# Pair attention on one core: extension of turned chunks by a GpSimd transfer, shift-20 products for eight steps at once, two folded pairs a round

## What was changed

The change has four parts. (1) From chunk 3 on the extension of a turned chunk is no VectorE copy any more but a transfer from SBUF to SBUF that GpSimd issues once the chunk is turned: 128 partitions x 16 duos x 80 bytes, which is 2,048 pieces. A chunk is turned 10 steps ahead of its first product instead of 6, and the products wait for the transfer's semaphore. (2) Where products are made four steps at a time, shift 20 is multiplied for all eight steps of a chunk in one instruction, behind the first half of its first four steps; it waits until TensorE has used the ring's places of all eight. (3) Two pairs of steps a round are folded, beginning at steps 12 and 20, instead of one at 16. (4) The steps without a plain score move with them (12 and 20 instead of 13).

```diff
--- before.py
+++ after.py
@@ -154,6 +154,7 @@
         slots_filled = sem("slots_filled")
         slots_emptied = sem("slots_emptied")
         xt_ready = sem("xt_ready")
+        rest_copied = [sem(f"rest_copied{s}") for s in range(2)]
         scaled_ready = sem("scaled_ready")
         gram_stored = [sem(f"gram_stored{s}") for s in range(2)]
         gram_loaded = sem("gram_loaded")
@@ -190,7 +191,8 @@
         inner_counts = {}
         made = 0
         for first, steps in group_at.items():
-            extra = 1 if steps > 1 or first % 2 == 0 else 0
+            whole_chunk = steps == CHUNK_STEPS // 2
+            extra = 1 if (first % CHUNK_STEPS == 0 if whole_chunk else steps > 1 or first % 2 == 0) else 0
             for s in range(first, first + steps):
                 inner_counts[s, 0] = made + 1 + extra
                 inner_counts[s, 1] = made + 2 + extra
@@ -200,13 +202,13 @@
             return inner_counts[s, half]
 
 
-        FOLD_AT = [16]
+        FOLD_AT = [12, 20]
         FOLD_ROUND = 1
         FOLD_ADD_AT = 8
         FOLD_SCORE_AT = 5
         folded = [r * ROUND_STEPS + at for r in range(FOLD_ROUND, ROUNDS) for at in FOLD_AT]
         fold_of = {t + part: (t, part) for t in folded for part in range(2)}
-        SCORE_GAPS = (13,)
+        SCORE_GAPS = (12, 20)
         plain = [s for s in range(STEPS) if s not in fold_of]
         scores_between, scores_behind, scored = {}, {}, []
         for s in range(STEPS + 1):
@@ -228,14 +230,15 @@
             return sum(s < r * ROUND_STEPS for s in scored)
 
 
-        TURN_AT = -6
+        TURN_AT = -10
+        COPY_FROM = 3
         SPREAD_AT = -2
         GRAM_AT = -3
 
         gram_after = {n * CHUNK_STEPS + GRAM_AT: n for n in range(2, CHUNKS)}
         gram_after.update({3: 0, 7: 1})
-        turn_after = {n * CHUNK_STEPS + TURN_AT: n for n in range(2, CHUNKS)}
-        turn_after[4] = 1
+        turn_after = {n * CHUNK_STEPS + TURN_AT: n for n in range(COPY_FROM, CHUNKS)}
+        turn_after.update({4: 1, 10: 2})
         spread_after = {n * CHUNK_STEPS + SPREAD_AT: n for n in range(1, CHUNKS)}
 
 
@@ -387,6 +390,11 @@
                 at = QUAD - 1 + quadrant % 2
                 nc.gpsimd.tensor_copy(sign_window[rows, at:at + 1], columns[rows, 3 * QUAD:3 * QUAD + 1]).then_inc(
                     windows_ready, 1)
+
+            for n in range(COPY_FROM, CHUNKS):
+                pool.wait_ge(x_turned, n + 2)
+                whole = xt[n % XT_RING][:, :].rearrange("p (d f) -> p d f", f=EXT)
+                pool.dma_start(whole[:, :, FIELDS:EXT], whole[:, :, 0:SPAN]).then_inc(rest_copied[n % 2], 16)
 
         @block.tensor
         def _(pe):
@@ -632,6 +640,7 @@
                     dve.wait_ge(x_loaded[n % 2], 64 * (n // 2 + 1))
                 if n >= XT_RING:
                     dve.wait_ge(slots_filled, count_to("gram", n - XT_RING))
+                    dve.wait_ge(inner_ready, inner_to((n - XT_RING + 1) * CHUNK_STEPS - 1, 1))
                 duos = slice(first * BLOCK // FIELDS, last * BLOCK // FIELDS)
                 whole = xt[n % XT_RING][:, :].rearrange("p (d f) -> p d f", f=EXT)
                 nc.vector.transpose(whole[:, duos, 0:FIELDS],
@@ -647,6 +656,8 @@
             def scale_rows(n):
                 if n == 1:
                     dve.wait_ge(wl_ready, 1)
+                if n >= COPY_FROM:
+                    dve.wait_ge(x_turned, n + 2)
                 if n >= SCALED_RING:
                     dve.wait_ge(slots_filled, count_to("gram", n - SCALED_RING))
                 whole = xt[n % XT_RING][:, :].rearrange("p (d f) -> p d f", f=EXT)
@@ -674,15 +685,21 @@
                     dve.wait_ge(xt_ready, 1)
                 elif s == FIRST_DUOS // STEP_DUOS:
                     dve.wait_ge(rest_extended, 1)
+                elif in_chunk == 0 and n < COPY_FROM:
+                    dve.wait_ge(xt_ready, n + 1)
                 elif in_chunk == 0:
-                    dve.wait_ge(xt_ready, n + 1)
+                    dve.wait_ge(rest_copied[n % 2], 16 * ((n - COPY_FROM) // 2 + 1))
                 if s >= INNER_RING:
                     dve.wait_ge(slots_filled, count_to("layer", s + steps - 1 - INNER_RING, 1))
                 to = (s % INNER_RING) * STEP
                 at = in_chunk * STEP_DUOS * EXT
                 for half in range(2):
                     shifts_to_19(to, at, steps * STEP_DUOS, xt[n % XT_RING], half)
-                    if half == 0 and (steps > 1 or s % 2 == 0):
+                    if half == 0 and steps == CHUNK_STEPS // 2:
+                        if in_chunk == 0:
+                            dve.wait_ge(slots_filled, count_to("layer", s + CHUNK_STEPS - 1 - INNER_RING, 1))
+                            shift_20(to, at, CHUNK_DUOS, xt[n % XT_RING])
+                    elif half == 0 and (steps > 1 or s % 2 == 0):
 
                         shift_20(to, at, max(steps, 2) * STEP_DUOS, xt[n % XT_RING])
 
@@ -772,7 +789,8 @@
                 if s in turn_after:
                     turn(turn_after[s], 0, BLOCKS)
                 if s in spread_after:
-                    extend(spread_after[s], 0, CHUNK_DUOS)
+                    if spread_after[s] < COPY_FROM:
+                        extend(spread_after[s], 0, CHUNK_DUOS)
                     scale_rows(spread_after[s])
                 r, after = s // ROUND_STEPS - 1, s % ROUND_STEPS
                 if r >= 0:
```

## The program it belongs to

```python
# r_x: (2048, 40, 64) float32; W1 (64, 64), b1 (64), W2 (1, 64), b2 (1), Wl (1, 64), bl (1)
ROW, COL = np.triu_indices(40, k=1)            # 780 pairs of fields
p, q = x[:, ROW, :], x[:, COL, :]
inner = p * q                                  # (2048, 780, 64)
h = relu(einsum('bpe,he->bph', inner, W1) + b1)
logits = einsum('bph,oh->bpo', h, W2) + b2
attn = softmax(logits, axis=1)                 # over the 780 pairs
pooled = sum(inner * attn, axis=1)
y = pooled @ Wl.T + bl
```

## The kernel as it stood

| | |
|---|---|
| time, median of 3 runs (range) | 1078.07 us (1077.74 to 1078.3) |
| profiled execution: its time, its span | 1078.68 us, 1076.9 us |
| TensorE (PE) busy | 1068.5 us, 99% |
| VectorE (DVE) busy, instructions | 1032.9 us, 96%, 791 |
| VectorE, durations of all its groups added up | about 1089 us |
| ScalarE (ACT) busy | 945.6 us, 88% |
| GpSimd (POOL) busy | 17.4 us, all in the first 60 us |
| chain that ended last | TensorE 96%, VectorE 3% |
| VectorE idle before the folding addition (L708), before the round's maximum (L693) | 13.3 us, 9.1 us in all |
| DMA | 304,448 packets, 51.28 MB; queue q1 takes 24.9% of the 16 engines' time |
| DMA from issue to landing: a chunk's rows of x, the gram matrices | 2.4 us, 3.7 us |
| granted clock of TensorE | 0.997 |

### Profiler output for the unedited kernel

The page is one execution under the profiler, slowest core; times in us unless marked ns, Lnnn a source line. Parts: engine busy times, 40 slices in busy tenths (PEclk is TensorE's granted clock), DMA queues, the critical chain, the costliest instruction groups (busy, mean ns, idle before and its releaser), DMA issues.

```text
span 1076.9 us, 61911 instructions
## 1 busy us (share of the span) xinstructions
PE 1068.5 (99%) x28470; PEld 527.8 (49%) x28470; DVE 1032.9 (96%) x791; ACT 945.6 (88%) x1188; POOL 17.4 (2%) x25
## 2 busy tenths in 40 slices
PE   9999999999999999999999999999999999999997
PEld 4544444444444544445445544455444444554455
DVE  8999999999999999999999999999999999999993
ACT  6889898898988989889898998989889898898986
POOL 5100000000000000000000000000000000000000
PEclk9999999999999999999999999999999999999998
DMA  4231312313213222132222322223231322313201
GB/s 63 43 71 29 70 30 37 74 31 67 44 27 70 36 63 42 29 68 44 56 40 32 66 43 61 37 33 67 40 67 31 69 34 37 74 27 70 31 13 39
DMA packets 304448, 51.28 MB, mean 48 GB/s; under 512 B 300096, under 2 KB 300096, under 8 KB 304192
## 3 DMA queue, kind: packets, MB, share of 16 engines
q1 hardware_dynamic: 302688, 47.16, 24.9%
q10 hardware_dynamic: 1504, 0.17, 0.1%
HBM read 34.16 MB, written 13.12 MB: 44 GB/s over the span
## 4 chain that ended last, share of the span: by engine, by line
PE 96%; DVE 3%; ACT 0%; issue 0%; POOL 0%; POOLq 0%; ACTq 0%; DVEq 0%
PE slot L446 58%; PE logit_bank L473 29%; PE slot L409 4%; PE slot L427 4%; DVE inner L664 2%; PE logit_bank L482 0%; ACT hidden L543 0%; PE slot L510 0%; DVE xt L637 0%; DVE weighted L738 0%; DVE inner L657 0%; DVE x_scaled L653 0%; ACT weight L562 0%; DVE xt L645 0%; DVE exp_bias L728 0%
## 5 line engine op out<-in xcount | busy, mean ns | idle before, releaser
L543 ACT ACTIVATE hidden<-slot,b_col 128x780 f32<-128x780 f32 x963 | 821.1, 910 | 92.1 <-PE slot L446 91.7
L664 DVE TENSOR_TENSOR inner<-xt 128x3040 f32<-128x3040 f32 (+2 forms) x276 | 849.4, 3080 | 0.8 <-ACT xt L578 0.3
L446 PE MATMUL slot<-inner,w_turned 64*32 64x390 f32 x15424 | 737.9, 488 | 0.5 <-DVE inner L664 0.4
L446 PEld LDWEIGHTS slot<-inner,w_turned 64*32 64x32 f32 x15424 | 298.5, 107 | 310.7 <-issue 253.4
L473 PE MATMUL logit_bank<-hidden,w_window 64*32 64x390 f32 x7712 | 420.4, 487 | 0.2 <-ACT hidden L540 0.2
L473 PEld LDWEIGHTS logit_bank<-hidden,w_window 64*32 64x32 f32 x7712 | 152.0, 105 | 165.5 <-ACT hidden L543 69.3
L409 PEld LDWEIGHTS slot<-xt,x_scaled 64*40 64x40 f32 x4096 | 45.8, 117 | 41.7 <-issue 40.8
L528 ACT COPY gram_rows<-slot 128x640 f32<-128x640 f32 x64 | 44.3, 693 | 19.2 <-PE slot L409 18.9
L543 ACT ACTIVATE hidden<-slot,columns 128x780 f32<-128x780 f32 x60 | 51.4, 907 | 7.6 <-PE slot L427 7.6
L637 DVE STREAM_TRANSPOSE xt<-x_rows 128x640 f32<-128x640 f32 (+1 forms) x65 | 53.7, 827 | 2.5 <-DMA x_rows<-in_r_x 2.5
L409 PE MATMUL slot<-xt,x_scaled 64*40 64x40 f32 x4096 | 53.6, 205 | 0.7 <-issue 0.4
(11 more groups left out here) (56 smaller groups left out, 80.9 us busy)
## 6 DMA issues: line engine op xcount, KB each, us to landing
x_rows<-in_r_x SPq DMA_DIRECT2D x252, 80.0 KB, 2.4
gram<-gram_dram SPq DMA_DIRECT2D x32, 400.0 KB, 3.7
gram_dram<-gram_rows SPq DMA_DIRECT2D x512, 12.5 KB
gram_dram<-gram_rows SPq DMA_DIRECT2D x256, 25.0 KB
x_rows<-in_r_x ACTq DMA_DIRECT2D x2, 60.0 KB, 2.2
x_rows<-in_r_x SPq DMA_DIRECT2D x2, 60.0 KB, 2.8
x_rows<-in_r_x SPq DMA_DIRECT2D x2, 20.0 KB, 1.7
x_rows<-in_r_x ACTq DMA_DIRECT2D x2, 20.0 KB, 2.1
```

What stands on the lines that cost most here:

```text
L446: last = nc.tensor.matmul(banks[to:to + QUAD, ab * BANK:ab * BANK + HALF], w1_turned[rows, part * QUAD:(part + 1) * QUAD], inner[rows, at: ...
L543: nc.scalar.activation(hidden[s % RING][:, half * PAIRS:(half + 1) * PAIRS].rearrange("p (a n) -> p a n", a=2), banks_of("layer", s, half) ...
L664: nc.vector.tensor_tensor(window_view(inner, to + half * HALF, [[PAIRS, duos], [SPAN, SHIFTS], [1, SPAN]]), window_view(fields, at + half ...
```

## Timing with the edit

Run time went up by 0.66%.

The changed kernel takes 1085.67 us (1083.43 to 1088.73, 4 runs) beside 1078.18 us (1077.74 to 1079.18, 4 runs) for the kernel before: the ratio is 1.0066, with a 95% interval of 1.0053 to 1.008. It is 0.7% slower, where 0.9% faster was forecast.

A forecast was written before the change was run, and what follows sets the result against it. TensorE was taken to bound the kernel: 1078.1 us less 9.8 (15 scores of 0.66 us) gave 1068.3, plus a little for VectorE's thinner lead: 1068.8 us, expected between 1067 and 1074.

The forecast's parts named there:

- TensorE bounds the kernel, and only what shortens its work can shorten the kernel: From 673 to 940 us: TensorE busy without a gap, 66.7 us a round; VectorE busy 64.7, with 2.0 us to spare.
- A score costs TensorE 0.66 us, so a second pair saves 0.66 us a round: A plain TensorE step of 1.97 us is three equal bundles, one a score; one score less in 15 rounds saves 9.8 us.
- On that path lies one thing, the second folded pair: On TensorE's path only the second folded pair counts, 9.8 us; a little was added for VectorE's thinner lead, 1068.3 to 1068.8.
- The transfer's wait is hidden: The GpSimd transfer has three large groups of VectorE products, over 13 us, to land in; other transfers need 2 to 4 us.
- The way to the other side that was named: GpSimd transfer slows VectorE by 0.8 us a chunk, 3.2 a round; kernel some 25 us slower, near 1103; slower had chance 0.09.
- VectorE's terms: Per round: addition +1.84 us, four extensions gone -1.29, shift-20 products merged -0.67; net about +0.4, VectorE 65.1 beside TensorE's 66.0.

## Review

### Why the prediction was wrong: two terms of TensorE's time

**The main cause.** The forecast was 1068.8 us, 9.8 us won by a second folded pair (two steps that share one score) in each of 15 rounds. The kernel takes 1085.67 us against 1078.18. Two things made that. The second pair wins next to nothing, because ScalarE's relus bound the steps that lose their score. And TensorE, which has no slack, runs dry of instructions more often: leaving out the new transfer took 4.2 to 4.8 us off the kernel, and leaving out the second pair 2 to 2.6 us, net of what it wins. In the undisturbed rounds the change wins 0.16 us, 2.2 us in fourteen; the delays above the shortest round grow from 0.9 to 9.4 us, and the first round is 0.7 us longer.

**"TensorE bounds the kernel, and only what shortens its work can shorten the kernel": half right.** It is 99% busy before and after, and VectorE kept up: it waits for ScalarE 21.8 us in all before its additions and maxima, about as before (22.4). But in a variant of the changed kernel that left TensorE's work as it was and cut ScalarE's relus around the pairs to half their columns, the time fell by 10.7 us. (The reading of 66.7 us a round was a quarter of 267 us; a round of the kernel before takes 66.17 us. The sum didn't use it.)

**"A score costs TensorE 0.66 us, so a second pair saves 0.66 us a round": this step failed.** A score's length was right, its worth was not. A step without a score needs 1.31 us of TensorE but 1.66 us of ScalarE, whose relu of 128x780 comes every 0.83 us when nothing holds it up. By the relus' starts the steps without a score take 1.60 us. In the changed kernel without its transfer, cutting the relus around the pairs to half their columns brought those steps to 1.31 us, the shortest round from 65.98 to 65.31 us, and the kernel from 1081.41 to 1070.71 us. That leaves an estimate of 66.62 us for a round without any pair: the one pair before (a round of 66.17 us) saved 0.45 us, the two after (65.98 us without the transfer) 0.64 us together. The second pair thus added 0.19 us a round instead of 0.66, as one of the old pair's two steps without a score had a gram matrix in it, in which the relus fit. The profile before told of the limit: the relu's mean was 910 ns and ScalarE was 88% busy; over one step of 1.97 us its two relus fit, over a step of 1.31 us they don't. An engine with 12% to spare on average was the bound just where the saving was to come. A folded pair also moves two scores into one later step, where TensorE pays in full.

**"On that path lies one thing, the second folded pair", and 0.5 us for all else: this failed too.** Instructions lie on it as well. They come in packets of 16 KB, 225 in the kernel, each a block of 256 instructions. Between 70 and 1040 us the kernel after has seven gaps of 0.5 us or more between the starts of matmuls, the kernel before none. Each ends 1.3 to 1.5 us after such a packet has landed, none with a semaphore that was late, and all seven stand exactly where TensorE enters a new block. A packet starts about when TensorE enters the block before its own, and lands 2.2 us after that in the median, against 1.8 us before the change. The shortest blocks, which have a gram matrix, take 3.1 us, and TensorE needs some 1.3 us from a landing, so behind such a block a packet that lands over 1.8 us after that moment can be too late (an estimate from these figures). TensorE entered 39 blocks less than 1.6 us after their packet had landed, 5 in the kernel before. Of the 9.4 us of delays 5.1 us arise within four instructions of a block's first; where the rest arises is not known. The page "Runtime: NRT & Kernel Launch" of the Trainium skill, section "Instruction fetch mechanics", says that instructions are refilled in blocks of 16 KiB (256 instructions) over a DMA queue of the engine's own, and calls the cost of crossing a boundary "mostly hidden". The trace agrees with the size (3.69 MB in 225 packets, and 57,568 recorded instructions of TensorE for the 57,600 that they hold); hidden the cost is not always in these runs.

**"The transfer's wait is hidden": right, and beside the point.** It lands 5.0 us after its issue (median), and VectorE's products waited 0.5 us in all. (The time for it was 13.2 us, four products of 3.3 us; they are two groups of four steps, not three.) Its cost is its traffic. Left out, the kernel took 1081.41 us with two pairs and 1079.36 us with one; left in, 1085.67 and 1083.56. A transfer of the same shape added to the kernel before, on a tile that nobody else touches, cost 3.9 us at the point where the changed kernel has its own, and 1.3 us four steps later.

**The way to the other side that was named, that the transfer slows VectorE by 0.8 us a chunk: it did not happen.** VectorE's products took 3,320 ns instead of 3,310, and the transfer is moved as 64 packets of 2.56 KB, not as 2,048 small pieces. So the forecast that the kernel could become slower rested on a mechanism that wasn't the one. GpSimd issues nearly every transfer in the same time, as its line in the changed kernel shows (min, median, max in ns):

```profile
L397 POOL DMA_DIRECT2D xt<-xt x61: 1151/1151/1386, 37.5 to 1029.6; - x61
...
DMA to landing us min/median/max: 3.8/5.0/8.0
```

The Trainium skill, "SBUF — State Buffer", section "SBUF: two separate sides", warns that VectorE in a mode with two ports can keep GpSimd from writing its descriptors. The issue shows no sign of it, as 1,151 ns is both the least and the median; the landings vary from 3.8 to 8.0 us, and no run here tells why.

**VectorE's terms: nearly right.** A shift-20 product of 320 elements takes 485 ns (464 were estimated), an addition 1,844 ns; from 673 to 940 us VectorE is busy 65.4 us in a quarter of the stretch (65.1 were expected), 2.8 us more than before in the whole stretch, which is 0.7 us a round where 0.4 were expected. VectorE did not set the time: TensorE's matmuls waited 0.2 us in all for its products, 0.4 us before.

**What stays open.** The second pair costs 2 us net although its undisturbed rounds are shorter, because the rounds with two pairs and no transfer lie 4.8 us above their shortest, those with one pair 1.1 us. A second pair changes how many instructions a round has and where the blocks' ends fall against the dense gram steps; that this is the reason was only argued. Nor is it shown how traffic delays an instruction packet. Leaving out the loads of x took 3.4 us off the changed kernel, with ranges that overlap a little; blocks entered less than 1.6 us after landing fell from 39 to 20, though packets more than 6 us apart were as many as before (27 and 26). In the stop at 986 us that packet began 2.6 us after TensorE had entered the block before, while the DMA engines stood nearly idle, so it isn't simply that they were full at that moment. Moving the changed kernel's transfer four steps later gave 1.0 us, within the runs' spread, where 3 were expected.

### What to carry to other kernels

Before work is taken off the bounding engine, look at the steps where it is taken off: the next engine's time in that very step (here two relus, 1.66 us, against 1.31 us) caps the saving, whatever its average share; a score is better left out of a step that has other work for TensorE, such as a gram matrix (a pair saved 0.45 us that way here, and 0.32 us the other). Where TensorE is at 99%, its instruction packets can be on the critical path too: a transfer that nobody waits for is not free (1.3 to 3.9 us here), and rows with "issue" behind a dense burst of matmuls are where to look for it. Compare the lengths of equal rounds: the shortest tells what the schedule allows, the sum above it what disturbances cost.

### What the runs showed of the hardware that was not expected

- A stretch in which TensorE counts as 99% busy can hide delays of 0.1 to 0.6 us a step; the starts of matmuls and relus show them, TensorE's busy share doesn't.
- TensorE resumes 1.3 to 1.5 us after an instruction packet of 16 KB has landed, when it had run dry, and in no kernel here entered a block of 256 instructions less than 1.2 us after its packet had landed; in the kernel after the packets take 0.9 to 1.8 us each and come 3.4 to 8.4 us apart.
- A packet is fetched only about one block ahead: it starts in the median 0.7 us (before) and 1 us (after) behind the moment at which TensorE enters the block before its own, and never more than 0.3 us ahead of that moment.
- A transfer of 128 partitions x 16 x 80 bytes from SBUF to SBUF that GpSimd issues shows as 64 packets of 2.56 KB, takes 1.15 us of GpSimd and lands in 5.0 us (3.8 to 8.0).
- The cost of an idle transfer depends on its place in the loop: 1.3 us in 61 chunks at one point, 3.9 us four steps earlier.
